# Cross-attention and a routed feed-forward on one core: the softmax shift as a row of the masked queries

**Profiler page.** The page is one execution under the profiler, slowest core; times in us unless marked ns, Lnnn a source line. Parts: engine busy times, 40 slices in busy tenths (PEclk is TensorE's granted clock), DMA queues, the critical chain, the costliest instruction groups (busy, mean ns, idle before and its releaser), DMA issues.

```text
span 322.1 us, 11089 instructions
## 1 busy us (share of the span) xinstructions
PE 308.9 (96%) x3611; PEld 261.7 (81%) x3611; DVE 202.5 (63%) x654; ACT 207.6 (64%) x597; POOL 212.0 (66%) x355
## 2 busy tenths in 40 slices
PE   8899999999999999999999899998999999999994
PEld 7666777777777777777776789898999999999994
DVE  2667687687888898887988655476435343434330
ACT  2357777777686768767675755565566666666661
POOL 6785757758789989899783478857353535344443
PEclk9999999999999999999999999999999999999999
DMA  7999910000000101101111321232212121212110
GB/s 215 332 400 408 346 37 2 2 3 2 19 19 19 36 18 36 35 19 35 35 49 38 100 68 57 79 99 90 68 51 73 45 73 50 71 49 75 42 41 3
DMA packets 19164, 26.07 MB, mean 81 GB/s; under 512 B 3205, under 2 KB 14342, under 8 KB 19120
## 3 DMA queue, kind: packets, MB, share of 16 engines
q1 hardware_dynamic: 15616, 18.56, 17.9%
q0 software_dynamic: 2784, 6.45, 5.7%
q10 hardware_dynamic: 720, 0.48, 0.7%
HBM read 17.85 MB, written 7.95 MB: 80 GB/s over the span
## 4 chain that ended last, share of the span: by engine, by line
PE 84%; issue 4%; POOL 4%; DVE 3%; ACT 2%; DMA 1%; POOLq 1%; SPq 0%; ACTq 0%; DVEq 0%
PE bank L562 17%; PE bank L308 10%; PE bank L385 10%; PE bank L546 9%; PE bank L368 6%; PE bank L573 4%; PE bank L315 4%; PE bank L331 3%; PE bank L477 3%; PE bank L431 3%; PE bank L462 2%; PE bank L346 2%; PE bank L441 2%; PE bank L435 2%; POOL scratch L1139 2%
## 5 line engine op out<-in xcount | busy, mean ns | idle before, releaser
L767 DVE TENSOR_REDUCE NM<-bank 128x4 f32<-128x512 f32 x128 | 84.5, 674 | 20.4 <-PE bank L368 20.3
L619 ACT ACTIVATE Ex<-bank 128x512 f32<-128x512 f32 x128 | 70.6, 614 | 32.2 <-PE bank L315 32.2
L562 PE MATMUL bank<-H,W2s 128*128 128x128 f32 x624 | 76.6, 276 | 0.0
L1193 POOL DMA_INDIRECT out<-OUT,G x39 | 39.1, 1004 | 56.6 <-DVE OUT L1006 54.2
L562 PEld LDWEIGHTS bank<-H,W2s 128*128 128x128 f32 x624 | 72.7, 192 | 0.2
L990 DVE COPY Ws<-WAll 128x774 f32 x39 | 22.6, 579 | 63.6 <-PE bank L573 59.3
L725 ACT ACTIVATE H<-bank,Ws 128x128 f32<-128x128 f32 x78 | 28.7, 367 | 47.8 <-PE bank L562 47.8
L716 ACT ACTIVATE H<-bank,Ws 128x128 f32<-128x128 f32 x156 | 44.5, 368 | 5.3 <-PE bank L546 2.9
L546 PE MATMUL bank<-GT,Ws 128*128 128x128 f32 x312 | 41.7, 277 | 1.8 <-ACT GT L707 1.0
L1139 POOL DMA_INDIRECT scratch<-Rows,pos x32 | 33.7, 1054 | 11.9 <-DVE pos L851 6.6
L546 PEld LDWEIGHTS bank<-GT,Ws 128*128 128x128 f32 x312 | 37.9, 192 | 2.7 <-ACT GT L707 1.4
(11 more groups left out here) (119 smaller groups left out, 498.1 us busy)
## 6 DMA issues: line engine op xcount, KB each, us to landing
G<-scratch SPq DMA_DIRECT2D x39, 128.5 KB, 2.1
W2All<-in_w SPq DMA_DIRECT2D x8, 512.0 KB, 11.2
WAll<-in_wa SPq DMA_DIRECT2D x8, 387.0 KB, 10.6
Rows<-in_x SPq DMA_DIRECT2D x7, 256.0 KB, 5.3
ctxs<-in_ctxT SPq DMA_DIRECT2D x7, 256.0 KB, 5.5
scratch<-PadTile SPq DMA_DIRECT2D x9, 128.5 KB, 10.8
out<-OUT,G POOLq DMA_INDIRECT x39, 2.5
B<-in_b SPq DMA_DIRECT2D x1, 512.0 KB, 15.4
```

Of the source, the lines that this page charges most:

```text
L562: ins = mm(ps2[h][:, 0:P], W2s[:, u, f * D2 + h * P:f * D2 + (h + 1) * P], H1[:, u, f, :], start=(f == 0), stop=(f == 3))
L619: A(Ex[:, n % 2, t * 512:(t + 1) * 512], psT[t][:, :], ACT.Exp, scale=SCALE).then_inc(S["exp_done"], 1)
L767: V.tensor_reduce(NM[:, n % 2, 32 * t:32 * t + NJ], (psT[0], psT[1], psS[0], psS[1])[t][:, :].rearrange("p (a b) -> p a b", b=P), axis=AX. ...
L1193: G_.indirect_dma_start(out=out, out_offset=bass.IndirectOffsetOnAxis(ap=G[:, c % NG6, 2 * D:ROW].bitcast(I32), axis=0), in_=OUT[:, c % NU ...
```

**Old kernel.**

| | before |
|---|---|
| time, median of 3 runs | 324.11 us (323.85 to 327.77) |
| the profiled execution's time, and its span | 323.85 us, 322.1 us |
| busy: TensorE matmul, VectorE, ScalarE, GpSimd | 308.9, 202.5, 207.6, 212.0 us |
| the chain that ended last: TensorE's share | 84% |
| of it the second scores (L308), the shift's matmuls (L315) | 10%, 4% |
| granted TensorE clock | full in every slice |

**Computes.**

```
x: (32, 128, 128), ctx: (32, 128, 128); 16 heads of width 8; 8 experts
q = layernorm(x) @ Wq.T + bq;  k, v = ctx @ Wk.T + bk, ctx @ Wv.T + bv
x = x + (softmax(q k^T / sqrt(8)) v) @ Wo.T + bo        # for each sequence and head
h = layernorm(x);  e = argmax(h @ Wr + br)              # one expert per token
x = x + gelu(gelu(h @ W1[e] + b1[e]) @ W2[e] + b2[e]) @ W3[e] + b3[e]
```

**Modification.** The key tile Kf gets two halves: in one the rows 16 to 31 of every group of 32 are ones, in the other rows 0 to 15 are. The masked queries of two heads then have free rows that meet those ones, and the turned maxima are put there by two DMA transfers from SBUF to SBUF for each sequence. RowOne and its 16 matmuls go; the second scores become two matmuls of 256 columns in each group in place of one of 512. ScalarE writes two key tiles in place of one and copies Sh between the first and the second exponential. TensorE turns the maxima ahead of the output's steps, and in odd slots the second norm's rows ahead of the maxima. SyncE issues the transfers slot by slot, and later token loads and the experts' weights in between.

```diff
@@ SyncE
+            def shift_rows(n):
+                p = n // 2
+                W(sp, "shT_sb", n + 1)
+                W(sp, "qm_ready", p + 1)
+                for half in range(2):
+                    free = 16 - 16 * half
+                    sp.dma_start(Qm[free:P:32, p % 2, 2 * half:2 * half + 2, (n % 2) * P:(n % 2 + 1) * P],
+                                 Sh[8 * half:8 * half + 8, n % 2, :]).then_inc(S[f"shift_in{n % 2}"], 16)
...
+            for i in range(-1, NB - 1):
+                shift_rows(i + 1)
+                e = i // 2
+                if i >= 0 and i % 2 == 0 and 4 + e < len(LOADS):
+                    tokens_in(4 + e)
+                    context_in(4 + e)
+                if i >= 0 and i % 2 and e <= NE:
+                    sp.dma_start(scratch[e * REGION:e * REGION + P, :], PadTile[:]).then_inc(S["pad_in"], 16)
+                    if e < NE:
+                        sp.dma_start(WAll[:, e, :], wa[:, e, :]).then_inc(S["w_in"], 16)
+                        sp.dma_start(W2All[:, e, :], w2[:, e, :]).then_inc(S["w_in"], 16)
...
@@ TensorE, scores_t
-                    mm(psT[t][:, :], Kf[r, p % 3, heads(n)], Qm[r, p % 2, :, heads(n)], start=True, stop=False,
-                       tile_position=(32 * t, 0))
-                W(pe, "shT_sb", n + 1)
-                for j in range(NJ):
...
-                        ins = mm(psT[t][:, j * P:(j + 1) * P], RowOne[r, j, :].bitcast(F32R),
-                                 Sh[r, n % 2, :].bitcast(F32R), start=False, stop=(j == NJ - 1),
-                                 tile_position=(32 * t, 0))
+                W(pe, f"shift_in{n % 2}", 32 * (n // 2 + 1))
+                for half in range(2):
...
+                        ins = mm(psT[t][:, half * T:(half + 1) * T], Kf[r, p % 3, half, heads(n)],
+                                 Qm[r, p % 2, 2 * half:2 * half + 2, heads(n)], start=True, stop=True,
+                                 tile_position=(32 * t, 0))
@@ TensorE, a slot
+                if seq(i - 3):
+                    heads_t(i - 3)
+                if i % 2 and pair_if(i, 7) is not None:
+                    normed2_t(pair_if(i, 7), i)
+                if seq(i + 1):
+                    shift_t(i + 1)
                 if seq(i - 2):
                     out_t(i - 2)
                 if seq(i - 4):
                     project(i - 4)
-                if seq(i + 1):
-                    shift_t(i + 1)
-                if seq(i - 3):
-                    heads_t(i - 3)
...
@@ ScalarE
+            def keys_out(p):
+                A(Kf[:, p % 3, 0, :], psA[:, T:2 * T], ACT.Identity, bias=Bk[:, 0:1], scale=C[:, C_PART:C_PART + 1])
+                A(Kf[:, p % 3, 1, :], psA[:, T:2 * T], ACT.Identity, bias=Bk[:, 1:2], scale=C[:, C_PART + 1:C_PART + 2]
+                  ).then_inc(S["kf_ready"], 1)
...
                 if seq(i):
                     exponentials(i, 0)
+                if seq(i + 1):
+                    shift_out(i + 1)
+                if seq(i):
                     exponentials(i, 1)
                 if seq(i - 3):
                     heads_out(i - 3)
-                if seq(i + 1):
-                    shift_out(i + 1)
```

More of the change, by code:

```diff
@@ L47 @@
 C_ROWA = C_ROW + NZ
-C_JROW = C_ROWA + NA
-C_ALL = C_JROW + NJ
+C_PART = C_ROWA + NA
+C_ALL = C_PART + 3
 def build(nc, x, ctxT, wqT, wkT, wvT, woT, bqkv, bo, wr, br, wa, w2, b3, cst, tok, out):
@@ L113, in build @@
         Sh = sb("Sh", [P, 2, P])
+        Bk = sb("Bk", [P, 2])
         Ex = sb("Ex", [P, 2, NH * P])
@@ L129, in build @@
             Qm = sb("Qm", [P, 2, NJ, T], where=att)
-            Kf = sb("Kf", [P, 3, T], where=att)
-            RowOne = sb("RowOne", [P, NJ, P], where=att)
+            Kf = sb("Kf", [P, 3, 2, T], where=att)
         with ExitStack() as ffn:
@@ L147, in build @@
         for name in """idle_set wqk_in small_in wv_in wo_in w_in tok_in lt_ready ones_ready tok_ready const_zero
-                ln_stats ln_rstd xn_ready bias_added xnT_ps xnT_sb kf_ready q_ps q_ready km_ready qm_ready v_ps v_sb
+                ln_stats ln_rstd xn_ready bias_added xnT_ps xnT_sb kf_ready q_ps q_ready km_ready qm_ready bk_ready shift_in0 shift_in1 v_ps v_sb
                 s_ps km_first k_first max_done shT_ps shT_sb st_ps exp_done pv_ps ot_sb d_ps on_ready e_ps oT_sb f_ps x2_ready
@@ L254, in _ @@
             sp.dma_start(Tok[:], tok).then_inc(S["tok_in"], 16)
[L255 to L261, removed]
-            sp.wait_ge(S["const_zero"], 2)
-            for e in range(NE + 1):
-                sp.dma_start(scratch[e * REGION:e * REGION + P, :], PadTile[:]).then_inc(S["pad_in"], 16)
+            tokens_in(3)
+            context_in(3)
+            def shift_rows(n):
[6 more added lines that the diff above has]
+                                 Sh[8 * half:8 * half + 8, n % 2, :]).then_inc(S[f"shift_in{n % 2}"], 16)
+            sp.wait_ge(S["const_zero"], 2)
+            for i in range(-1, NB - 1):
[9 more added lines that the diff above has]
+                        sp.dma_start(W2All[:, e, :], w2[:, e, :]).then_inc(S["w_in"], 16)
+                    else:
+                        sp.dma_start(B3[:], b3).then_inc(S["w_in"], 16)
             sp.wait_ge(S["pad_in"], 16 * (NE + 1))
@@ L303, in scores_t @@
                 W(pe, "exp_done", 4 * n)
[L304 to L307, removed]
-                    mm(psT[t][:, :], Kf[r, p % 3, heads(n)], Qm[r, p % 2, :, heads(n)], start=True, stop=False,
-                       tile_position=(32 * t, 0))
-                W(pe, "shT_sb", n + 1)
-                for j in range(NJ):
+                W(pe, f"shift_in{n % 2}", 32 * (n // 2 + 1))
+                for half in range(2):
                     for t in range(NG):
                         r = slice(32 * t, 32 * t + 32)
-                        ins = mm(psT[t][:, j * P:(j + 1) * P], RowOne[r, j, :].bitcast(F32R),
-                                 Sh[r, n % 2, :].bitcast(F32R), start=False, stop=(j == NJ - 1),
+                        if half == 0 and t < 2:
+                            W(pe, "max_done", 4 * min(n + 1, NB - 1) + t + 1)
+                        ins = mm(psT[t][:, half * T:(half + 1) * T], Kf[r, p % 3, half, heads(n)],
+                                 Qm[r, p % 2, 2 * half:2 * half + 2, heads(n)], start=True, stop=True,
                                  tile_position=(32 * t, 0))
-                        if j == NJ - 1:
+                        if half:
                             ins.then_inc(S["st_ps"], 1)
@@ L492, in _ @@
                     pe.wait_ge(S["lt_ready"], 1)
-                    pe.wait_ge(S["ones_ready"], 4)
+                    pe.wait_ge(S["ones_ready"], 3)
                 if seq(i):
                     scores_t(i)
+                if seq(i - 3):
[4 more added lines that the diff above has]
+                    shift_t(i + 1)
                 if seq(i - 2):
@@ L501, in _ @@
                     project(i - 4)
-                if seq(i + 1):
-                    shift_t(i + 1)
-                if seq(i - 3):
-                    heads_t(i - 3)
-                p, v, q = pair_if(i, -4), pair_if(i, 0), pair_if(i, 7)
+                p, v = pair_if(i, -4), pair_if(i, 0)
                 if i % 2 == 0:
@@ L512, in _ @@
                     values(v)
-                if q is not None:
-                    normed2_t(q, i)
                 if seq(i + 2):
@@ L526, in _ @@
                 if i == -1:
-                    spin(8)
+                    spin(12)
                 if i % 2:
@@ L612, in shift_out @@
                 W(act, "shT_ps", n + 1)
-                nc.scalar.copy(Sh[:, n % 2, :].bitcast(F32R), psX1[:, P:2 * P]).then_inc(S["shT_sb"], 1)
+                W(act, f"shift_in{n % 2}", 32 * (n // 2))
+                W(act, "e_ps", n - 3)
+                nc.scalar.copy(Sh[:, n % 2, :], psX1[:, P:2 * P]).then_inc(S["shT_sb"], 1)
             def exponentials(n, t):
@@ L666, in late @@
                     W(act, "km_ready", p - 3)
-                    A(Kf[:, p % 3, :], psA[:, T:2 * T], ACT.Identity, bias=Bqkv[:, 1:2]).then_inc(S["kf_ready"], 1)
+                    W(act, "st_ps", 8 * (p - 2))
+                    keys_out(p)
                 if p is not None:
@@ L683, in _ @@
             W(act, "k_first", 1)
-            A(Kf[:, 0, :], psA[:, T:2 * T], ACT.Identity, bias=Bqkv[:, 1:2]).then_inc(S["kf_ready"], 1)
+            W(act, "bk_ready", 1)
+            keys_out(0)
             for i in range(FIRST, NB):
@@ L766, in maxima @@
                     W(dve, "shT_ps", n - 1)
-                V.tensor_reduce(NM[:, n % 2, 32 * t:32 * t + NJ],
-                                (psT[0], psT[1], psS[0], psS[1])[t][:, :].rearrange("p (a b) -> p a b", b=P),
+                V.tensor_reduce(NM[:, n % 2, 0:16].rearrange("p (a b) -> p a b", b=8)[:, :, 2 * t:2 * t + 2],
+                                (psT[0], psT[1], psS[0], psS[1])[t][:, :].rearrange("p (a b c) -> p a b c", b=2, c=P),
```

(11 more changed lines are left out.)

**Effect.** The kernel now needs 3.1% more time.

The changed kernel took 335.52 us (median of 3 runs, 334.18 to 336.56) against 324.11 us before: a ratio of 1.0313, with a 95% interval of 1.0187 to 1.0439. It is slower by some 2 to 4%, where a small gain was forecast. The profiled execution took 336.56 us, with a span of 334.7 us.

The account below looks back on a forecast made before the run. TensorE's own work was taken to bound the attention slots, with ScalarE taking the gain away in odd ones. 16 x 0.40 - 16 x 0.1 = 4.8 us off 324.1 gave 319.3 us, range 312.5 to 325.5 us.

Parts of the forecast that it names:

- The removed matmuls: Attention slots: the shift's matmuls take 0.40 us of TensorE's chain per slot; even slots win all of it, 16 x 0.40 us.
- The odd slots: Odd attention slots: ScalarE's second key tile and copy delay the exponentials and next first scores; each loses some 0.1 us.
- The transfers: Odd slots: copy ends about 2.5 us in; with 2.1 us for transfer it lands at 4.6, before the next slot at 5.1.
- A transfer held up by the weights: Strongest way to a loss: 3.1 us to landing, odd slots 5.6 us, 3.2 us lost, 327.3 us; slower by over 2%: 0.11.
- The start: Preamble: fewer steps on GpSimd may, with odd slots lacking a second norm, add a little gain; not sized.

**Why the prediction was wrong.**

The change was forecast to win 4.8 us (324.1 to 319.3 us) and lost 11.4: it took 335.5 us. The main cause is a new chain in odd slots: with the second key tile and the early turning of the second norm's rows, ScalarE's second exponential ended 0.6 us later, and the slot grew by as much, from 4.99 to 5.59 us, where the removed matmuls should have shortened it. Leaving out the second key tile gave 331.6 us, turning the rows late again 330.8 us, both together 329.3 us with odd slots of 4.77 us; with the transfers left out as well, and so the shift itself, the kernel took 323.1 us, no longer slower than before. Between the starts of slots 5 and 31 the first two were worth 7.6 us and the transfers a further 1.7; in the whole time the medians give 6.2 us to each.

- **The removed matmuls: right in kind, less in size.** They cost 0.40 us of TensorE's own chain, and even slots were forecast to win all of it. They fell from 5.45 to 5.17 us, 0.28 us. With the key tile, the early rows and the transfers away, the 26 slots from the start of slot 5 to that of slot 31 went from 133.3 to 129.7 us, 3.6 us in all: far from the 10.4 us that 26 times 0.40 makes. Odd slots came to 4.80 us and no lower, as their first scores still waited for ScalarE's second exponential. In an even slot the first scores take 0.54 us of the chain in place of 0.44, which is most of what is missing there; why was not taken apart.
- **The odd slots: the step that failed.** The forecast saw ScalarE's chain and sized it well: the exponentials 0.2 us later (measured 1.65 against 1.48 us into the slot, 0.17) and the second ending 0.5 us later (measured 3.18 against 2.56 us, 0.62). Part of that is luck: with the rows turned late, which took away a wait that the forecast had not seen, the pair ended 0.37 us later than before, counted from the start of the first key tile (67.50 + 0.64 - 65.25 = 2.89 against 115.65 - 113.13 = 2.52). The forecast then let the first scores, which reuse that bank, end only 0.1 us later. That took the wait inside their stretched 0.64 us for slack. It was none. In every odd slot from 7 to 27 of the kernel before, the second of their four matmuls began 0.05 us after the second exponential had ended, up to 0.20 us behind the first; in the changed kernel it is 0.05 us again. In even slots of the kernel before, where TensorE comes to them later, all four began together, 0.31 us after it. So in odd slots the exponential already set when they could go on, at best TensorE came to them at the same moment, and whatever delays it goes into the slot. They ended 0.76 us behind it (116.41 - 115.65). By the forecast's own times the odd slot should have been 116.15 + 0.76 - 116.41 = 0.50 us longer, and the sum -16 x 0.40 + 16 x 0.50 = +1.6 us, no gain. The profile shows no idle time there, since other matmuls are under way; what shows is the length of the group of four (start us, us: an odd and an even slot before, the odd slot after; the exponentials end at 84.59, 89.45 and 69.43):

```profile
84.44 0.89 PE L368 MATMUL bank<-Km,Qr 32*128 32x512 f32 x4
89.76 0.51 PE L368 MATMUL bank<-Km,Qr 32*128 32x512 f32 x4
69.00 1.28 PE L381 MATMUL bank<-Km,Qr 32*128 32x512 f32 x4
```

- **A wait that was not seen.** The second norm's rows are turned in the half of a PSUM bank from which ScalarE has just read the queries. In their old place, after the output's steps, it was free by then. In the new one they wait for it: ScalarE's last query tile ended at 68.03 and the turning began at 68.08, though TensorE was through with its earlier steps at 67.6. The maxima stand behind them, and the copy, ahead of the second exponential, waits for the maxima. That is 0.36 us of an odd slot, by the run that undid it; the second key tile is 0.46.
- **The transfers: not free.** The forecast took 2.1 us from issue to landing from a larger load and called it enough. Each sequence has two transfers, whose issues hold the queue 0.53 us each. From the start of the second issue until both had landed 1.60 us went by without weights ahead, 2.86 us behind them. Leaving the transfers out alone won 3.1 us and odd slots did not move (5.60 us), so they are not what stretched those. But they cost more once the slots are short: with the key tile and the early rows undone, the second scores waited 3.9 us for them in all (2.2 as changed), and leaving them out won 6.2 us. A transfer held up by the weights was the forecast's way to a loss, at 327.3 us; the odd slots lost more without it.
- **The start: taken as a small gain, it was a loss.** Slot 5 began 4.2 us later. About 1.6 us of that is VectorE's wait for the key weights, placed ahead of the first norm; with that wait moved behind the sums the first second scores began at 18.37 us in place of 19.95 (single executions; with the wait in place other kernels began at 19.25 to 20.42). Another 0.9 us is the longer run of idle matmuls while the first transfer is under way (2.88 us against 1.99). The remaining 1.7 us fell in the first slots and was not taken apart. In the profiled execution the granted clock fell there too, to 0.50 from 28 to 30 us, where the kernel before had 1.00. With the rows turned late it did not fall at that place, but there a pair of transfers stood 4.05 us in the chain ahead of the second scores.

The chain of the changed kernel at a pair of transfers without weights ahead, and then through a slot whose transfers stand behind the weights (start us, us, what):

```profile
37.69 0.53 SPq L265
38.22 0.04 issue
38.27 1.60 DMA Qm<-Sh
...
93.53 1.08 PE bank L328 x16
...
95.12 0.27 ACT Sh L629
95.39 0.02 issue
95.40 0.53 SPq L265
95.93 0.04 issue
95.97 2.86 DMA Qm<-Sh
98.83 0.25 issue
99.08 1.15 PE bank L328 x16
```

The second slot is 5.55 us long by this chain, and from the copy's end to the next scores it is nothing but issue and transfer. The Trainium skill, DMA: Bandwidth & Descriptors, "Issuing engines are not separate DMA queues", says that DMAs of all issuing engines share the same 16 DMA engines and that the time to initiate one is usually small beside the DMA itself. The first half no run here tests, since SyncE issued the weights and these transfers alike. The second does not hold for these transfers of 4 KB: the two issues are 1.1 us of the 2.18 us (39.87 - 37.69) from the start of the first issue to landing.

One part stays open. In the changed kernel's profiled execution TensorE was granted half its clock (0.50, 1.2 of 2.4 GHz) around 192 to 194 us, after a stretch in which it had idled, and the part behind slot 31 took 2.7 us longer than before. In four of the six experiments the granted clock did not fall where the slots end and the feed-forward begins, and that part took 146.7 to 148.1 us, as before (147.7). So the change need not cost these 2.7 us. It may bring them often, though: the mean granted clock was 0.990, 0.990 and 0.995 in the three runs of the changed kernel and 0.994 to 1.000 in 20 runs of the kernel before that were made beside the experiments. What that is worth can be seen where only the biases were moved: two runs at 0.99 took 335.2 us, two at 1.00 took 332.9 and 333.1. Rows of the kernel after (window; busy and count of PE, PEld, DVE, ACT, POOL; granted clock; DMA share; GB/s):

```profile
188.00:190.00 2.00, 1.14 (x11) 0.76 (x11) 1.46 (x5) 0.43 (x3) 1.26 (x2) 1.00 0.35 82
...
192.00:194.00 2.00, 2.00 (x29) 1.69 (x31) 0.88 (x5) 1.05 (x5) 0.00 (x0) 0.50 0.41 132
```

**What to carry to other kernels.**

A chain that runs through one engine without a gap can still be held by another: a group of instructions that is longer than its like in the neighbouring slot may be waiting inside. Look what had just ended when its parts began; if that is another engine's work, it is already on the path, with no slack. Before a step is moved ahead in an in-order engine, list what its buffers wait for at the new place, and who stands behind it. Work taken off a full engine pays only as far as the next engine's chain, and adding instructions to that chain in the same change can turn the gain round.

**What the runs showed of the hardware that was not expected.**

- An activation of 128 x 256 from PSUM with a bias and a scale per partition took 0.56 us, starting 0.46 us apart, against 0.47 us and 0.36 us apart with a bias alone: the two key tiles held ScalarE 0.91 us (66.28 to 67.19).
- A pair of transfers of 4 KB from SBUF to SBUF took about as long as a load of 128.5 KB from DRAM: 2.18 us from the start of the first issue to landing against 2.0 us. The Trainium skill, DMA: Bandwidth & Descriptors, "Anatomy of one DMA", gives a fixed cost of about 2.0 us for GpSimd's path, most of it the receipt of the last write; these went by SyncE's queue, so no run here tests that figure; 2.18 us for the pair, its two issues included, lies near it.
- Two delays in one chain added up: 0.46 and 0.36 us alone, 0.82 us together.
